# A graph network's first dense stage, key loads and layer-norm root: three reorderings in one change

**Profile.** One profiled execution on the slowest core, in us unless ns is written; L12 is line 12 of the kernel. 1 busy time (PEld: TensorE's weight loads), 2 busy tenths in 40 slices (PEclk: granted clock), 3 DMA queues, 4 the chain that ended last, 5 costly groups with the idle time before them and its releaser, 6 DMA issues. The chain is left out here.

```text
span 5363.9 us, 59937 instructions
## 1 busy us (share of the span) xinstructions
PE 3283.6 (61%) x11618; PEld 1803.2 (34%) x11618; DVE 3443.5 (64%) x11169; ACT 2319.2 (43%) x5207; POOL 2293.4 (43%) x1913
## 2 busy tenths in 40 slices
PE   4777888886466488483222533332332379999998
PEld 1223444444144244242112522222322333333333
DVE  6994555554476677686445644334545458888888
ACT  2334667665477345252542220001332345555554
POOL 3556556531566153351432527777888810000000
PEclk9997777776588699796555655555555589999999
DMA  2002333332233122122765943434333322222221
GB/s 105 0 0 70 98 100 99 99 99 77 61 85 89 41 54 54 36 62 52 178 159 116 239 92 85 77 75 85 77 82 78 76 76 79 79 79 79 76 78 64
DMA packets 662716, 443.44 MB, mean 83 GB/s; under 512 B 280178, under 2 KB 589407, under 8 KB 662115
## 3 DMA queue, kind: packets, MB, share of 16 engines
q1 hardware_dynamic: 388994, 274.17, 18.1%
q0 software_dynamic: 128000, 96.21, 9.5%
q10 hardware_dynamic: 145475, 70.43, 5.0%
HBM read 233.67 MB, written 210.61 MB: 83 GB/s over the span
## 5 line engine op out<-in xcount | busy, mean ns | idle before, releaser
L1950 PE MATMUL last_ps_z<-k_w,last_at 128*128 128x512 f32 x1568 | 749.9, 611 | 0.0
L2044 DVE SCALAR_TENSOR_TENSOR last_res<-last_zc,last_gate,last_res 128x128 f32<-128x128 f32 (+1 forms) x1960 | 558.6, 347 | 42.3 <-issue 1.8
L599 POOL DMA_INDIRECT gat_g<-gat_out,gat_rec x200 | 251.6, 1258 | 404.0 <-DMA gat_rec<-records_d 318.7
L1950 PEld LDWEIGHTS last_ps_z<-k_w,last_at 128*128 128x128 f32 x1568 | 276.4, 191 | 321.7 <-issue 321.7
L599 POOL DMA_INDIRECT gat_g<-in_x,gat_rec x200 | 259.1, 1296 | 285.1 <-DMA gat_rec<-records_d 188.0
L2005 ACT ACTIVATE last_zc<-last_ps_z 128x768 f32<-128x768 f32 x392 | 319.8, 816 | 65.1 <-PE last_ps_z L1950 45.7
L1213 POOL DMA_INDIRECT hop_g<-hop,hop_rec x200 | 251.4, 1257 | 90.4 <-issue 57.6
L1326 POOL DMA_INDIRECT node_rows<-gate_row,gate_rec x200 | 250.9, 1254 | 61.0 <-issue 60.4
L1338 POOL DMA_INDIRECT gate_g<-hops_sum,gate_rec x200 | 243.5, 1218 | 77.2 <-issue 60.0
L1530 POOL DMA_INDIRECT first_recinf<-node_info,first_recidx x200 | 242.4, 1212 | 76.8 <-issue 60.6
L1360 PE MATMUL gate_ps_m<-k_ident,gate_msg 125*128 125x125 f32 x100 | 27.4, 429 | 384.4 <-DVEq L1454 384.4
(11 more groups left out here) (335 smaller groups left out, 9169.9 us busy)
## 6 DMA issues: line engine op xcount, KB each, us to landing
node_rows<-first_row SPq DMA_DIRECT2D x97, 528.0 KB
last_row<-node_rows SPq DMA_DIRECT2D x97, 528.0 KB
first_x<-in_x SPq DMA_DIRECT2D x97, 256.0 KB
out<-last_res SPq DMA_DIRECT2D x97, 256.0 KB
gat_out<-gat_orow SPq DMA_DIRECT2D x75, 224.0 KB
hop<-hop_orow ACTq DMA_DIRECT2D x50, 224.0 KB
gat_rec<-records_d SPq DMA_DIRECT2D x75, 84.0 KB
rank_keyb_src<-in_src SPq DMA_DIRECT2D x1, 6250.0 KB, 18.2
```

What stands on the lines that cost most here:

```text
L599: nc.gpsimd.indirect_dma_start(g[w][:, k * T + t, :], None, src[:, :], bass.IndirectOffsetOnAxis(ap=rec[w][:].bitcast(I32)[:, t, word:word ...
L1950: return nc.tensor.matmul(ps_z[b][0:q, hs, :], at_[c % 2][:, t, 0:q], K.w3[:, hs, :], start=start, stop=not start)
L2044: nc.vector.scalar_tensor_tensor(out=res[w][0:q, t, :], in0=zc[c % 2][0:q, t, k, :], scalar=gate[c % 3][0:q, t, k:k + 1], in1=before, op0= ...
```

**Timings so far.**

| what | value |
|---|---|
| median of 3 runs | 5365.11 us (5354.57 to 5365.77) |
| profiled execution, its own time | 5365.92 us |
| span of its trace | 5363.9 us |
| TensorE / VectorE / ScalarE / GpSimd busy | 61% / 64% / 43% / 43% |
| first `first_x` load issued, last `node_rows` store issued | 417.5 us, 1308.7 us |
| first and last gather of attention layer 0 | 1391.2 us, 1767.3 us |

**Computes.**

```python
edge_index = jnp.stack([src, dst])                       # dst sorted
h = jnp.maximum(_layernorm(x, axis=-1), 0.0)
x = x + gatv2_three_layers(h, edge_index, edge_attr_32)  # softmax over the edges of each dst
h = jnp.maximum(_layernorm(x, axis=-1), 0.0)
x = x + gcn(h, edge_index)                               # x @ weight, degree norms, self loops
h = jnp.maximum(_layernorm(x, axis=-1), 0.0)
x = x + three_hop_mean(h, src, dst, edge_weight)         # (h + A h + A A h + A A A h) / 4
h = jnp.maximum(_layernorm(x, axis=-1), 0.0)
x = x + gated_gcn(h, edge_index)                         # 8 relu(x W_k + b_k) weighted by a softmax
```

**Patch.** Three parts. In `first_tensor` the block of the `t1` transposes moves from behind `y` to the head of TensorE's step, ahead of `xa`. The key copies and the edge rows are loaded by ScalarE's queue in the constants phase, behind the constants' own loads, with the first 500 keys as transfers of their own; their buffers and semaphores now span both phases, and a clearing of semaphores with a barrier is added behind `ranks`. In attention layer 0 the root and its reciprocal become exp(-0.5 ln(var)) on ScalarE, with one preload of a table set; VectorE's reciprocal goes.

```diff
@@ -117,6 +120,21 @@
                 sp.dma_start(K.b3s[n:n + 1, :, :].rearrange("p k d -> p (k d)"), b3p[n][:]).then_inc(s.s_dma2, 16)
             sp.wait_ge(s.s_dma2, 16 * (6 + 2 + len(K.tabe)))
 
+        @block.scalar
+        def _(act):
+
+            act.wait_ge(s.s_load, 16 * NLOADS)
+            tiles = lambda x: x.rearrange("(t p) -> t p", p=P)
+            act.dma_start(K.raw[:, 0, :], tiles(a["src"])).then_inc(K.s_rows, 16)
+            act.dma_start(K.raw[:, 1, :], tiles(a["dst"])).then_inc(K.s_rows, 16)
+            act.dma_start(K.rowf[:, 2, :], tiles(a["edge_weight"])).then_inc(K.s_rows, 16)
+            for k in KEYS:
+                act.dma_start(K.keyb[k][:, 0:CH], a[k][0:CH].rearrange("(o e) -> o e", o=1).to_broadcast((D, CH))
+                              ).then_inc(K.s_keys0, 16)
+            for k in KEYS:
+                act.dma_start(K.keyb[k][:, CH:], a[k][CH:].rearrange("(o e) -> o e", o=1).to_broadcast((D, K.E - CH))
+                              ).then_inc(K.s_keys1, 16)
+
         @block.gpsimd
         def _(g):
             nc.gpsimd.memset(K.ident[:], 0.0)
@@ -170,13 +188,10 @@
 
 def ranks(nc, K, a):
 
-    KEYS = ("src", "dst")
-    with phase(nc, "rank", ["s_rows", "s_keyb", "s_cast", "s_tp", "s_zero"]
+    with phase(nc, "rank", ["s_cast", "s_tp", "s_zero"]
                + [f"{n}_{k}" for n in ("part", "down", "along", "copied", "looked", "counted", "dotted") for k in KEYS]
                ) as (block, s):
-        keyb = {k: s.sb(f"keyb_{k}", [D, K.E], I32) for k in KEYS}
-        raw = s.sb("raw", [K.NT, 2, P], I32)
-        rowf = s.sb("rowf", [K.NT, 3, P])
+        keyb, raw, rowf = K.keyb, K.raw, K.rowf
         coli = s.sb("coli", [P, K.NT], I32)
         keyi = s.sb("keyi", [P, K.NT], I32)
         colp = {k: s.sb(f"colp_{k}", [P, K.NT]) for k in KEYS}
@@ -192,19 +207,11 @@
         look = {(k, b): s.ps(f"look_{k}{b}", [P, LO]) for k in KEYS for b in (0, 1)}
         pt = s.ps("pt", [P, 3, K.NT])
 
-        @block.sync
-        def _(sp):
-            tiles = lambda x: x.rearrange("(t p) -> t p", p=P)
-            sp.dma_start(raw[:, 0, :], tiles(a["src"])).then_inc(s.s_rows, 16)
-            sp.dma_start(raw[:, 1, :], tiles(a["dst"])).then_inc(s.s_rows, 16)
-            sp.dma_start(rowf[:, 2, :], tiles(a["edge_weight"])).then_inc(s.s_rows, 16)
-            for k in KEYS:
-                sp.dma_start(keyb[k][:], a[k].rearrange("(o e) -> o e", o=1).to_broadcast((D, K.E))).then_inc(s.s_keyb, 16)
-
         @block.tensor
         def _(pe):
 
             pe.wait_ge(s.s_cast, 1)
+            pe.wait_ge(K.s_rows, 48)
             for n in range(3):
                 last = nc.tensor.transpose(pt[:, n, :], rowf[:, n, :], K.ident[0:K.NT, 0:K.NT])
             last.then_inc(s.s_tp, 1)
@@ -245,7 +252,7 @@
         @block.vector
         def _(v):
             nc.vector.memset(zb[:], 0.0).then_inc(s.s_zero, 1)
-            v.wait_ge(s.s_rows, 48)
+            v.wait_ge(K.s_rows, 48)
             nc.vector.tensor_copy(rowf[:, 0:2, :], raw[:]).then_inc(s.s_cast, 1)
             v.wait_ge(s.s_tp, 1)
             for n, k in enumerate(KEYS):
@@ -261,7 +268,7 @@
                 nc.vector.tensor_copy(colc[k][:], coli[:])
                 v.drain()
             nc.vector.tensor_copy(K.wcol[:], pt[:, 2, :])
-            v.wait_ge(s.s_keyb, 32)
+            v.wait_ge(K.s_keys0, 32)
             v.drain()
 
             def onehot(c, t, k):
@@ -296,6 +303,8 @@
                                                accum_out=earlier[k][:, bass.ds(n, 1)]).then_inc(dotted, 1)
 
             for c in peeled(v, K.NCH):
+                if again(c):
+                    v.wait_ge(K.s_keys1, 32)
                 for t in range(T):
                     for k in KEYS:
                         onehot(c, t, k)
@@ -680,6 +689,8 @@
         def _(act):
             def body(n, u, stage):
                 c0, c1, c2, c3, c4, c5 = (stage(d) for d in range(6))
+                if first_layer and isinstance(n, int) and n == 0:
+                    nc.scalar.preload_act_table_set("natural_log_exp_and_others")
                 if c5:
                     c, w, at = c5
                     act.wait_ge(s.s_o, c + 1)
@@ -692,7 +703,9 @@
                 if c0 and first_layer:
                     c, w, at = c0
                     act.wait_ge(s.s_var, c + 1)
-                    nc.scalar.activation(L.sd[:], L.var[:], ACT.Sqrt).then_inc(s.s_sd, 1)
+                    nc.scalar.activation(L.sd[:], L.var[:], ACT.Ln)
+                    nc.scalar.drain()
+                    nc.scalar.activation(L.rstd[:], L.sd[:], ACT.Exp, scale=-0.5).then_inc(s.s_sd, 1)
                 if c1:
                     c, w, at = c1
                     act.wait_ge(s.s_xp, c + 1)
@@ -784,8 +797,9 @@
                 if c0 and first_layer:
                     c, w, at = c0
                     v.wait_ge(s.s_sd, c + 1)
-                    ln_scale(nc, v, L, 2 * T)
-                    nc.vector.drain().then_inc(s.s_sc, 1)
+                    nc.vector.scalar_tensor_tensor(out=L.shift[:], in0=L.mv[:, :, 0], scalar=-1.0, in1=L.rstd[:],
+                                                   op0=ALU.mult, op1=ALU.mult).then_inc(s.s_sc, 1)
+                    v.drain()
                 if c4:
                     c, w, at = c4
                     v.wait_ge(s.s_dt, c + 1)
@@ -1673,6 +1687,14 @@
 def first_tensor(nc, pe, s, F, K, groups, n):
 
     NG = len(groups)
+    if 0 <= n - 1 < NG:
+        c, (at, q) = n - 1, groups[n - 1]
+        pe.wait_ge(s.s_h1, c + 1)
+        if c:
+            pe.wait_ge(s.s_c1, c)
+        for t in range(LT):
+            last = nc.tensor.transpose(F.t1[:, t, 0:q], F.h1[0:q, t, :], K.ident[0:q, 0:q])
+        last.then_inc(s.s_t1, 1)
     if n + 1 < NG:
         c, (at, q) = n + 1, groups[n + 1]
         pe.wait_ge(s.ld[c % XSLOTS], 16 * (c // XSLOTS) + 16)
@@ -1691,14 +1713,6 @@
             nc.tensor.matmul(F.y[c % 2][0:q, t, :], F.ht1[:, t, 0:q], K.w1[:], start=False, stop=False)
         nc.tensor.matmul(F.y[c % 2][0:q], K.onesb[0:3, 0:q], K.b3s[:, HEADS + 1:HEADS + 2, :].to_broadcast((3, LT, D)),
                          start=False, stop=True).then_inc(s.s_y, 1)
-    if 0 <= n - 1 < NG:
-        c, (at, q) = n - 1, groups[n - 1]
-        pe.wait_ge(s.s_h1, c + 1)
-        if c:
-            pe.wait_ge(s.s_c1, c)
-        for t in range(LT):
-            last = nc.tensor.transpose(F.t1[:, t, 0:q], F.h1[0:q, t, :], K.ident[0:q, 0:q])
-        last.then_inc(s.s_t1, 1)
     if 0 <= n - 6 < NG:
         c, (at, q) = n - 6, groups[n - 6]
         pe.wait_ge(s.s_c3, c + 1)
@@ -2087,8 +2101,14 @@
             K.col = {k: sb(c1, f"col_{k}", [P, K.NT]) for k in ("src", "dst")}
             K.occ = {k: sb(c1, f"occ_{k}", [P, K.NT]) for k in ("src", "dst")}
             K.wcol = sb(c1, "wcol", [P, K.NT])
-            constants(nc, K, a)
-            ranks(nc, K, a)
+            K.s_rows, K.s_keys0, K.s_keys1 = (nc.alloc_semaphore(n) for n in ("key_rows", "keys_first", "keys_rest"))
+            with ExitStack() as c0:
+                K.keyb = {k: sb(c0, f"keyb_{k}", [D, K.E], I32) for k in KEYS}
+                K.raw, K.rowf = sb(c0, "raw", [K.NT, 2, P], I32), sb(c0, "rowf", [K.NT, 3, P])
+                constants(nc, K, a)
+                ranks(nc, K, a)
+            nc.clear_and_free_semaphores([K.s_rows, K.s_keys0, K.s_keys1])
+            nc.all_engine_barrier()
             node_table(nc, K)
             dense_first(nc, K, a)
         with ExitStack() as c2:
```

More of the change, by code:

```diff
@@ L36 @@
 J_LINK, J_POSD, J_W, J_NSTART = 0, 1, 2, 3
+KEYS = ("src", "dst")
 class Box:
```

**Forecast.** The prediction took a loop through ScalarE, VectorE and TensorE to bound each step of the first dense stage. Stage 32 us, keys 24 us and root 6 us sum to 62 us: 5365 - 62 = 5303 us, between 5250 and 5340.

**Outcome.** New time over old: 0.9749, so faster.

The changed kernel takes 5230.88 us (median of 4 runs, 5221.8 to 5233.69) against 5365.44 us: 0.9749 of the time before, 95% interval 0.973 to 0.9767, or 135 us faster. The forecast was 5303 us, its range 5250 to 5340 us; the direction was right, but the forecast gain, 62 us, is less than half of the measured one. The profiled execution took 5221.8 us, its span 5220.0 us.

A forecast was written before the change was run, and what follows sets the result against it.

The forecast's parts named there:

- The loop: First dense stage: the transposes close a loop through three engines; moved, the copy waits only for `y`, 0.66 us leaves.
- a late `xa`: First dense stage: `xa` starts 0.66 us later against 0.83 us spare; at the lower clock the gain goes into late `y`.
- its way to a slower time: First dense stage: later `xa` delays `y`, TensorE's clock falls throughout, 98 steps some 0.8 us longer, 5413 us; slower: chance 0.04.
- The term for the stage: First dense stage: moving the transposes saves 0.66 us in half of 98 steps, 32 us.
- The keys: Ranking: its 26.69 us wait for keys mostly goes when they are issued in the constants phase, 24 us.
- The root: Attention 1: most of the 28.2 us of root table loads are hidden; the reciprocal leaves the path, 25 x 0.25 = 6 us.

**Why the forecast was right in direction and wrong in size.**

**The main cause.** The change gained 135 us, and its reordering of TensorE alone, without the key loads and the new root, gained 117 us (0.9782 of the time before, interval 0.9766 to 0.9799). It did two things to the first dense stage. It took the transposes out of the loop: a step at the full clock went from 7.36 to 6.82 us, 98 x 0.54 = 53 us. And it kept TensorE's clock up: from 500 to 1000 us the granted clock went from 0.77 to 0.81 up to 0.91 to 0.98 of 2.4 GHz, which ended an alternation of steps of 8.06 and 9.03 us. The second part was measured by itself: the old order with four idle-time transposes added to every step, which nothing reads, kept the clock at 0.93 to 0.97, had ordinary steps of 7.35 us and was 71 us faster. 53 + 71 = 124 us lie within the interval of the 117 us, 108 to 126 us. The stage itself, from first load to last store, took 891.2 us before, 815.5 us with those added transposes and 766.5 us with the reordering alone: some 76 us for the clock, some 49 us for the shorter loop, by one trace each.

**The loop was read rightly.** The forecast said that the transposes close the loop and that the copy would wait for `y` alone after the move. The trace after shows just that releaser: the copy starts when `y` ends, every 6.82 us in an ordinary step. The saving per step, 0.54 us, was a little less than the 0.66 us of the transposes' own duration.

**The step that failed: the clock was taken as given.** The forecast let 0.66 us count in only half of the 98 steps, 32 us, because a late `xa` (the matmul that the moved transposes now precede) would eat the gain wherever the clock was low, and it let the clock vary only for the worse, in its way to a slower time. But the steps were slow because of the clock, and the clock was low because of how TensorE's work lay in the step. With the clock up, `xa` ends before the residual row is there (`y` waits 0.49 us for it), so the gain is not eaten in an ordinary step and counts in nearly all; and the alternation of 8.06 and 9.03 us goes away too. What is left is about every tenth step, of 10 to 12 us, in which VectorE computes edge records. The term for the stage was 32 us; the stage shrank by 128.7 us.

**What holds the clock is settled in part.** Two simple readings failed. The total of TensorE's waits: with the gate logits' matmuls nearly removed from the new order, a step had 1.89 us of waits, more than the old order's 1.75 us at the full clock, and the clock stayed at 0.90 to 0.97. The length of the step: with a copy added to the loop in the new order a step took 7.31 us, about as long as the old one's 7.36 us, and the clock stayed at 0.89 to 0.94, with two copies and 7.79 us at 0.86 to 0.91, where the old order had 0.77 to 0.81. So length does not decide it alone, though the clock sank as copies were added. What is shown is that the place counts: beside `xa`, the transposes make one stretch with it and leave waits of about 0.7 us ahead of that stretch and 0.5 us ahead of `y`, where there was a wait of 0.92 us before `xa` and one of 0.83 us after it. Filling about half of the first of those two waits, in the old order, had the same effect. Which property of this pattern the gate answers to stays open. The Trainium skill, "TensorE: Matmul & The Clock Gate", section "A second HAM failure mode: psum-queue depth-cycling", tells of a kernel in which frequent short idles between groups of matmuls made the clock swing between its two levels; the alternation of 8.06 and 9.03 us in the trace before, with its waits of 0.92 and 0.83 us, agrees with it, and the forecast would have done well to ask for it.

**The keys.** The forecast counted 24 us from loading them earlier; the first tile of the ranking came 4.7 us earlier. The transfers did land earlier, but the constants phase ends only when its own last transfers, three of 2.5 KB, have landed, and these now waited 24.6 us behind 12 MB of keys, against 1.1 us before. The forecast had named small constants that share the queues, and gave them, the wait for the rest of the keys and the barrier less than 3 us together. With the two large transfers issued after that end, the wait was 1.1 us again and the dense stage began 11.5 us earlier than with the change; in the time of the whole, 0.9754 of the time before against 0.9749 with the change, no gain was seen, and 11.5 us are too few to be resolved there. The Trainium skill, "DMA: Bandwidth & Descriptors", section "Queues, rings and completion order", says that a DMA engine takes turns between queues packet by packet, but that a semaphore's increment lands only after every earlier write of that engine, across its queues; the wait of 24.6 us, on another queue than the keys, fits the second statement, but no run here tells it from a mere sharing of the engines' time.

**The root.** Forecast 6 us, measured 4.9 us from the first gather of attention 1 to that of attention 2. The table loads, 22 at the root and 23 at the exponential, 28.2 + 29.5 = 57.7 us, are gone but for one, and the wait ahead of the root grew from 62.2 to 97.0 us: nearly all of them had been hidden, as the forecast said. No run had the root alone: over all traces the same stretch takes 474.6 to 477.8 us with the new root (five runs) and 477.8 to 480.2 us with the old (three), so the gain is some 4 us and not much more than their scatter. The Trainium skill, "ScalarE: Activation LUTs", section "What ACT_TABLE_LOAD costs", gives about 1283 ns for a load, as the trace does.

The key loads and the root together show 4.7 + 4.9 us in the trace, while the change and the reordering alone differ by 0.33%, 18 us, with intervals of 0.18% on either side that touch; whether the rest of this difference is real was not shown.

**What to carry to other kernels.**

Treat TensorE's granted clock as something that the order of its work can change, not as a condition: where steps of one loop alternate between two lengths, price the change at both clock levels, and give a chance to the case that it lifts the clock in the whole stage. Adding matmuls that nothing reads in TensorE's idle time is a cheap test of how much of a stage's time the clock is. When loads are moved into an earlier phase, look for the small transfers whose landing that phase's end waits for.

**What the runs showed of the hardware.**

Extra work on TensorE made a stage faster: 392 transposes were added in its waits, the granted clock of the stretch from 800 to 900 us rose from 0.79 to 0.93, and 71 us went. A wait of 4.53 us on TensorE was followed by an `xa` of 1.92 us in place of 1.02 us, and one step later it took 1.02 us again. Three transfers of 2.5 KB on one queue took 24.6 us to be seen as landed while 12 MB were under way on another, 1.1 us without them.
